# Recommendation tower: picked rows joined in halves, layer 3 and the store at other places

## The edit

`join` copies five of the ten tables at a time. For a macro tile's first tile the halves stand behind `pick(m, 6)` of the macro tile before and behind the eviction of its own first transposes; for the second tile at the old place, and behind `pick(m, 4)`. Layer 3 moves on TensorE and ScalarE from ahead of the tenth table to the end of the macro tile. SyncE issues the store of y a macro tile later, between other loads.

```diff
@@ SyncE
                     load_dense(m, t)
+                if m >= 3:
+                    store(m - 3)
                 for j in range(IDS, NS):
@@
-            next_inputs(1)
-            for m in range(2, NM):
+            for m in range(1, NM):
                 next_inputs(m)
-                store(m - 2)
-            store(NM - 2)
-            store(NM - 1)
+            for m in range(NM - 3, NM):
+                store(m)
@@ TensorE, gram_products
-                    pe.wait_ge(joined[t], m + 1)
+                    pe.wait_ge(joined[t], 2 * (m + 1))
@@ TensorE, macro_tile
                 gram_products(m, 1, 2)
-                if before:
-                    layer3(m - 1)
                 if ahead:
                     select(m, 9)
                     transposes(m + 1, 0, 0)
                 gram_products(m, 1, 3)
                 if ahead:
                     transposes(m + 1, 0, 1)
+                if before:
+                    layer3(m - 1)
@@ ScalarE, pick
-                    if j == 0:
-                        act.wait_ge(joined[1], m + 1)
+                    if j % IDS == 0:
+                        act.wait_ge(joined[1], 2 * m + j // IDS + 1)
@@ ScalarE
-            def join(m, t):
+            def join(m, t, part):
+                j0, j1 = part * IDS, (part + 1) * IDS
                 wait(act, gram_filled, (m - 1) * (TILES * UNITS) + (t + 1) * UNITS)
                 if t == 0:
+                    k = start_use(j1 - 1) if m == 0 else x_use(m - 1, "table", j1 - 1)
                     for i in range(2):
-                        act.wait_ge(x_moved[i], x_before(m, -EARLY, i))
-                copy(x_slots(t, 1 + NG, F).rearrange("d b f -> d f b"),
-                     picked[:, :, t * P:(t + 1) * P]).then_inc(joined[t], 1)
+                        act.wait_ge(x_moved[i], x_before(max(m - 1, 0), k + 1, i))
+                copy(x_slots(t, 1 + NG + j0, 1 + NG + j1).rearrange("d b f -> d f b"),
+                     picked[:, j0:j1, t * P:(t + 1) * P]).then_inc(joined[t], 1)
@@ ScalarE, macro_tile
-                join(m, 1)
+                join(m, 1, 0)
                 if ahead:
                     pick(m, 0)
@@
                     pick(m, 4)
+                join(m, 1, 1)
                 transposes(m, 1, 2)
@@
                     pick(m, 6)
+                    join(m + 1, 0, 0)
                 gram_products(m, 1, 0)
@@
                 gram_products(m, 1, 2)
-                if before:
-                    layer3(m - 1)
                 if ahead:
                     pick(m, 9)
-                    join(m + 1, 0)
                     transposes(m + 1, 0, 0)
+                    join(m + 1, 0, 1)
                 gram_products(m, 1, 3)
                 if ahead:
                     transposes(m + 1, 0, 1)
+                if before:
+                    layer3(m - 1)
@@ ScalarE, ahead of the first macro tile
-            join(0, 0)
+            join(0, 0, 0)
             transposes(0, 0, 0)
+            join(0, 0, 1)
             transposes(0, 0, 1)
```

## What the kernel has to compute

```python
e = jnp.stack([tbl_0[ids[:, 0]], ..., tbl_25[ids[:, 25]]], axis=1)       # [2048, 26, 128]
combined = jnp.concatenate([dense[:, None, :], e], axis=1)               # [2048, 27, 128]
inter = jnp.einsum('bfd,bgd->bfg', combined, combined)[:, iu, ju]        # 351 pairs, f < g
h = jnp.concatenate([dense, inter, dense], axis=1)                       # [2048, 607]
h = jnp.maximum(h @ W_top1 + b_top1, 0.0)                                # 512
h = jnp.maximum(h @ W_top2 + b_top2, 0.0)                                # 256
y = h @ W_top3                                                           # [2048, 1]
```

## Baseline

| what | before |
|---|---|
| time, median of 3 runs | 467.18 us (466.64 to 467.9) |
| the profiled execution's own time | 471.12 us |
| its span in the trace | 469.3 us |
| busy: TensorE (PE) | 409.2 us, 87% |
| busy: VectorE (DVE) | 292.3 us, 62% |
| busy: GpSimd (POOL) | 280.2 us, 60% |
| busy: ScalarE (ACT) | 243.8 us, 52% |
| PE busy from 191 to 238 us (47 us) | 44.26 us, granted clock 1.00 |
| PE busy from 426 to 470 us (44 us) | 36.59 us, granted clock 0.90 |

### Profiler output for the unedited kernel

How to read it: one execution, slowest core, us unless ns; L and a number is a source line. 1 busy time by engine, 2 the same in 40 slices (tenths; PEclk the granted TensorE clock), 3 DMA queues, 4 the chain that set the end, 5 groups by cost and what they waited for, 6 DMA issues and landing times.

```text
span 469.3 us, 8681 instructions
## 1 busy us (share of the span) xinstructions
PE 409.2 (87%) x3384; PEld 388.1 (83%) x3384; DVE 292.3 (62%) x445; ACT 243.8 (52%) x542; POOL 280.2 (60%) x263
## 2 busy tenths in 40 slices
PE   1765977889998999979998999979998999859977
PEld 1655877879997899969996899869997899749866
DVE  4997646777764856587674766496675767422341
ACT  2443546195437644394438734484438634574452
POOL 0888777576765576757676476727665576717000
PEclk9999899799999999999999999999999999979979
DMA  7995162222313251142313261246216151202000
GB/s 195 250 261 168 43 119 64 52 64 58 96 41 66 63 116 41 51 90 55 99 41 78 61 107 41 57 79 87 67 41 96 53 101 41 51 13 52 7 1 0
DMA packets 24608, 35.92 MB, mean 77 GB/s; under 512 B 6296, under 2 KB 18720, under 8 KB 24568
## 3 DMA queue, kind: packets, MB, share of 16 engines
q1 hardware_dynamic: 16376, 18.57, 19.0%
q0 software_dynamic: 8192, 16.79, 13.9%
HBM read 35.33 MB, written 0.01 MB: 75 GB/s over the span
## 4 chain that ended last, share of the span: by engine, by line
PE 65%; DVE 15%; DMA 7%; ACT 6%; issue 5%; SPq 1%; POOL 0%; ACTq 0%
PE gram_ps L407 19%; PE x_ps L388 12%; PE x_ps L389 11%; DVE hot L814 11%; PE tail_ps L448 5%; PE tail_ps L449 5%; PE tail_ps L450 5%; DMA ids_all<-in_selected_ids_dram 4%; PE x_ps L371 4%; PE tail_ps L440 3%; ACT x L603 3%; DMA rows<-in_tbl_dram,ids_sb 2%; ACT pairs L603 2%; DVE pairs L793 2%; DVE gram L793 1%
## 5 line engine op out<-in xcount | busy, mean ns | idle before, releaser
L337 POOL DMA_INDIRECT rows<-in_tbl_dram,ids_sb x256 | 279.4, 1092 | 153.2 <-PE x_ps L388 66.3
L814 DVE TENSOR_TENSOR hot<-ids_all,row_f 125x1024 fp32r<-125x1024 int32 x160 | 189.0, 1220 | 74.8 <-PE x_ps L389 39.9
L388 PE MATMUL x_ps<-hot,table_hi 125*128 125x256 f32 x640 | 167.0, 297 | 28.1 <-DVE hot L814 16.5
L389 PE MATMUL x_ps<-hot,table_lo 125*128 125x256 f32 x640 | 160.5, 286 | 0.0
L388 PEld LDWEIGHTS x_ps<-hot,table_hi 125*128 125x128 f32 x640 | 124.4, 194 | 36.9 <-issue 29.2
L389 PEld LDWEIGHTS x_ps<-hot,table_lo 125*128 125x128 f32 x640 | 124.7, 195 | 0.0
L407 PE MATMUL gram_ps<-x 128*108 128x108 f32 x1024 | 112.7, 265 | 1.3 <-issue 1.3
L407 PEld LDWEIGHTS gram_ps<-x 128*108 128x108 f32 x1024 | 106.8, 180 | 3.1 <-issue 2.1
L603 ACT ACTIVATE picked<-x_ps 128x256 f32<-128x256 f32 x80 | 30.7, 383 | 93.3 <-PE x_ps L389 93.1
L603 ACT ACTIVATE gram<-gram_ps 44x208 f32<-44x208 f32 (+3 forms) x136 | 46.0, 338 | 41.4 <-PE gram_ps L407 38.1
L371 PE MATMUL x_ps<-ident,rows 128*128 128x128 f32 x272 | 44.4, 279 | 16.9 <-ACT x L603 13.3
(11 more groups left out here) (79 smaller groups left out, 345.9 us busy)
## 6 DMA issues: line engine op xcount, KB each, us to landing
ids_all<-in_selected_ids_dram SPq DMA_DIRECT2D x80, 128.0 KB, 6.1
rows<-in_tbl_dram,ids_sb POOLq DMA_INDIRECT x256, 2.6
x<-in_tbl_dram SPq DMA_DIRECT2D x6, 448.0 KB
stage<-in_tbl_dram SPq DMA_DIRECT2D x3, 448.0 KB
rows<-in_r_dense_features_dram SPq DMA_DIRECT2D x16, 64.0 KB, 1.8
stage<-in_W_pairs_dram SPq DMA_DIRECT2D x1, 702.0 KB
stage<-in_W_dense_dram SPq DMA_DIRECT2D x2, 256.0 KB
stage<-in_W_dram SPq DMA_DIRECT2D x1, 512.0 KB
```

Of the source, the lines that this page charges most:

```text
L337: pool.indirect_dma_start(out=rows[t][:, slot, :], out_offset=None, in_=tables[GATHERED[slot - 1]], in_offset=bass.IndirectOffsetOnAxis(ap ...
L388: first = pe.matmul(bank, table_hi[j][:, c, :], v, start=(c == 0), stop=False)
L389: last = pe.matmul(bank, table_lo[j][:, c, :], v, start=False, stop=(c == VC - 1))
L814: dve.tensor_tensor(hot[h][:], ids_all[0:VK, j % IDS, :].unsqueeze(1).broadcast_to([VK, HALF, MACRO]), row_f[0:VK, these].unsqueeze(2).bro ...
```

## Timing with the edit

New time over old: 0.9565, so faster.

| what | before | after |
|---|---|---|
| time, median of 10 runs each, on one chip | 466.96 us (465.19 to 469.55) | 447.31 us (443.98 to 449.75) |
| ratio | | 0.9565, 95% interval 0.9532 to 0.9597 |
| the profiled execution's own time; its span | 471.12; 469.3 us | 443.6; 441.8 us |
| mean granted clock of TensorE in that execution | 0.966 | 0.984 |
| busy: TensorE; ScalarE; VectorE | 409.2; 243.8; 292.3 us | 397.7; 243.6; 292.1 us |

What follows compares the result with a forecast made beforehand. The prediction took TensorE, with short gaps, as the bound: 467 - 14 (seven boundaries) - 3 (last macro tile) = 450 us, with a microsecond or so of gain taken off, so 451 us, 445 to 458 us in 8 of 10 cases.

Steps and rivals of the forecast that it cites:

- the forecast of 17 us, less a microsecond or so: Whole kernel: 14 us at seven boundaries plus 3 us at the last macro tile, a microsecond or so taken off.
- Where the change acts TensorE is the bound, with short gaps: Steady macro tile: TensorE bounds the kernel, waiting 1.5 us for ScalarE's copy into x and 0.7 us for one-hot rows.
- The join's 1.5 us: Macro tile boundary: TensorE's wait for the eviction behind ScalarE's 2.74 us join; claimed to go with the join by halves.
- the 0.7 us: Steady macro tile: TensorE's wait for one-hot rows; most claimed to go once the ids' loads no longer follow the store.
- gaps that reappear: Next one-hot build, its buffers freed only by reads of the table before: a microsecond or so off the gain.
- About 2 us per boundary: Macro tile boundaries: the eviction wait and most of the one-hot wait go, about 2 us in each of seven, 14 us.
- 3 us at the end: Last macro tile: halving the 4.03 us wait for pair columns and the slow stretch behind it gives about 3 us.
- slow stretch: Last macro tile, behind the pair-column wait: a Gram unit of 3.21 us against 1.77 us later, as at the lower clock.
- The way to the other side: Inside the tile: TensorE waits for both moved halves, 2.8 us in seven tiles, 19.6 us, giving 470 us; slower 0.04.

## Afterwards

### Why the prediction was right in time and wrong in its sum

The time was forecast at 451 us, 445 to 458, and measured at 447.31 us. The main cause of the gain is that the store of y left the thread that ran through every macro tile boundary: copy of y, store, loads of the next ids, one-hot builds, third table on TensorE. With that thread cut, ScalarE's order at the boundary began to count, and the joins by halves and layer 3's place then shortened it; with the store kept at its old place these two made the kernel slower, 481.57 us against 468.22. The steady tile, from ScalarE's ninth pick to the next, fell from 52.12 to 48.80 us. All of that lies between the ninth pick and the third table's products on TensorE: 16.62 to 17.32 us before, 13.67 us after, and from there to the next ninth pick 35.1 us in both.

That the forecast of 17 us, less a microsecond or so, came near the 19.65 us measured is in part luck: the boundary was priced too low, the end too high, and one of the three moves not at all.

- **Where the change acts TensorE is the bound, with short gaps.** The gaps were there: in a steady tile it waited 1.5 us for an eviction and 0.7 us for one-hot rows, and after the change 0.8 us in all. But at the boundary TensorE did not set the time: from the copy of y at 196.92 us to the third table's one-hot rows at 210.41 us the thread ran through ScalarE, SyncE's queue, the landing of the ids and VectorE.
- **The join's 1.5 us would go by the halves, and most of the 0.7 us by the store, as two gaps that add up.** This is the step that failed: the gaps were not separate. With the joins by halves alone the tile stayed at 52.07 us and the kernel took 466.36 us against 468.22 (ratio 0.9951, interval 0.9909 to 0.9994): the 1.5 us went, and the wait for one-hot rows grew from 0.7 to 2.1 us, because the ids still landed behind the store. With the store alone the tile gained 1.4 us, twice what was forecast (461.94 us, 0.9867). Joins and store together took 449.56 us (0.9593): 4.1%, where the two alone add to 1.8%. The chain of waits before showed it: the store and the ids stood in it, the eviction did not. With the joins whole and by halves alike, each steady tile was as long as the landing of its ids plus 48.33 to 48.40 us.
- **The 0.7 us would mostly go.** It did not: in the full change TensorE still waits 0.8 us per tile for one-hot rows. What the store's move took away was VectorE's 5.9 us of waiting for ids, which had pushed the whole thread back; the 0.8 us left stand at the next one-hot build, where the forecast had taken off a microsecond for gaps that reappear.
- **About 2 us per boundary.** Too small: 3.32 us per tile were gained. TensorE's counted idle time did fall by about 2 us (in one tile of 51.74 us from 2.74 to 0.78 us), but the time it counts as busy fell too (49.00 to 48.02 us), so its listed waits understate the gain.
- **Layer 3's move was not priced at all.** With layer 3 at its old place and all the rest moved, the tile is 49.48 us, so the move is worth 0.68 us by the tile; the intervals of the two times overlap, and it was not tried by itself. With the joins by halves but the store at its old place it makes the kernel slower than before: 481.57 us, tile 56.22 us, because the copy of y, for which the store waits and behind it the ids, comes 3.7 us later in the tile.
- **3 us at the end, by halving the 4.03 us wait and its slow stretch.** Too large for these two: in the profiled executions the wait fell to 2.83 us, and the slow Gram unit only from 3.21 to 3.10 us, against 1.77 us for the next. All that follows the ninth pick of the seventh macro tile, the last boundary included, shrank by 4.25 us there.
- **The way to the other side: the moved halves hold up evictions inside the tile.** It did not come. The half behind the seventh pick takes 1.49 us and the Gram copy starts right behind it, but in a steady tile TensorE has no wait for that copy. ScalarE pays 47.2 us for 32 halves against 44.0 us for 16 whole joins, off the bound.

SyncE issued each store as soon as the copy of y ended (the copy from 196.92 to 197.55 us, the store at 197.56) and the ids only then (197.87). The Trainium skill, DMA: Bandwidth & Descriptors, section "Anatomy of one DMA — SWDGE (gpsimd) path", says that a semaphore wait of a DMA happens on the issuing sequencer before dispatch; these three starts agree with it for SyncE's queue.

### What to carry to other kernels

Where the list of one issuing engine puts a store ahead of loads, as SyncE's did here, the loads wait for what the store waits for; look in the chain of waits for a store or its queue between two macro tiles, and move it behind loads that could go early. A wait of the busiest engine is worth its length only if it lies on that chain: a gap beside a longer parallel thread moves to the next wait when it is closed, as 1.5 us did here. Parts of one change that act on the same boundary are judged by leaving each out of the whole: alone the joins changed no tile, left out of the whole they cost 1.23 us per tile, and layer 3's move turns from a gain into a loss without the store's.

### What the runs showed of the hardware

The tile followed the landing of the ids while they were in the thread: in the kernel before, landings of 3.41 and 3.96 us gave tiles of 51.74 and 52.30 us (ninth pick at 193.93, 245.67 and 297.97 us). The same load took from 3.00 to 4.33 us to land in ten tiles of two kernels, and each tile took 48.33 to 48.40 us more than its landing. After the change every one of the five tiles took 48.80 us.

With layer 3 late and the store at its old place TensorE waited 5.75 us in a stretch, and the granted clock for the next 3.8 us was 0.50, the lower level of 1.2 GHz; its matmuls of one-hot rows took 0.41 us there against 0.28 us. That the clock drops behind idle time is also what the Trainium skill says, in TensorE: Matmul & The Clock Gate, section "What's actually happening", where the idle state passes 4 of 8 pulses; the 0.50 agrees. Here that cost the kernel little: two of the five tiles took 0.3 to 0.4 us longer from the landing of the ids to the third table's products (9.61 and 9.65 us against 9.28), the other three nothing, since VectorE's builds ended later than TensorE's slow products. The kernel was slow because layer 3's copy of y, and with it the ids, came 3.7 us later in the tile.
